# Expert results read back by batch during the last eight tiles, with two DRAINs on GpSimd in the first expert block

## Chip, cores and metric

The kernel runs on one core of a Trainium2 chip. The metric is the device time of one execution in microseconds (us), lower is better; three runs of the kernel before are known, and one further execution was profiled.

## What is computed

Four layers stand behind each other on x of shape (4, 512, 128), each added to its input (the reference, cut):

```python
x = x + attention(layernorm(x))
x = x + ffn(layernorm(x))          # 8 experts, the best two of each token
x = x + spectral_block(layernorm(x))   # a convolution by FFT, gates, a GELU layer
x = x + ffn(layernorm(x))
def ffn(x):
    logits = einsum('btd,ed->bte', x, Wr)
    topk_vals, topk_idx = top_k(softmax(logits), 2)
    router_weights = topk_vals / topk_vals.sum(-1)
    h = silu(einsum('btd,efd->btef', x, W1)); y = einsum('btef,edf->bted', h, W2)
    return einsum('bte,bted->btd', gate, y)   # gate: router_weights at the two experts
```

## The kernel before

Tokens lie in 16 tiles of 128 rows, four to a batch (TPB = GT = 4, four batches). The program has two blocks, each with one hand-written stream of instructions for each engine: `attention` (attention and the first expert layer) and `ssm` (the spectral layer and the second expert layer). Between them every semaphore of the first block is cleared and all engines meet at a barrier (L103, L104). Nothing is reordered: an engine that waits holds all that stands behind it in its stream, and a DMA is issued by the engine in whose stream it stands (SyncE's and GpSimd's in the expert layers).

**An expert layer** (class `Router`, class `Experts`). The router picks two experts for each row. GpSimd scatters each row twice into `xs_dram`, in a list for each expert (L461, 64 indirect DMAs in both layers together). VectorE's `plan` (L311) turns the counts of rows into 39 slot tiles of 128 rows, and for each an expert and a place in DRAM. It runs three times: after two batches it plans tiles 0 to 8, after three tiles 9 to 16, after all four tiles 17 to 38 (`FIRST`, `STAGES`). For one slot tile the steps are: SyncE loads its rows (L590); TensorE transposes (L563); VectorE copies the expert's first weights (L523); TensorE multiplies (L571); ScalarE does the SiLU (L553); TensorE multiplies by the second weights (L582); VectorE copies y out of PSUM (L537, L539); GpSimd scatters the 128 rows of y to `ys_dram`, each to its token's place (L597). These are spread over five steps of the loop `over_slot_tiles`: in step i VectorE copies the weights of tile i and y of tile i - 3, GpSimd scatters tile i - 4. The tiles 24 to 35 are a loop in the program, the others are written out. There are four buffers for y.

**After the 39 tiles.** SyncE waits until every scatter has landed (L603) and reads the results back, eight loads of 256 KB, two for a batch (L607). VectorE computes the two gates of each token (L350) with ScalarE's exponential (L389); ScalarE scales the first results (L613), GpSimd adds them to x (L620), VectorE multiplies and adds the second (L627). In the second block SyncE stores x batch by batch (L633).

**The start of `ssm`.** VectorE takes mean and variance of each batch (L1687, L1690), GpSimd the inverse root for two norms at once (L1929 to L1932, a power), VectorE normalizes (L1698), TensorE transposes (L2102) and multiplies, ScalarE applies sigmoids (L2038), GpSimd normalizes once more for the residual (L1939) and multiplies the forget gates (L1947), on which VectorE's `turn_back` (L1713) waits.

## Time and profile before

| | us |
|---|---|
| median of 3 runs | 667.75 |
| the three runs | 662.71, 667.75, 669.26 |
| the profiled execution | 662.25 |
| its span, first to last instruction | 660.5 |
| busy in the span: TensorE matmul, VectorE, GpSimd, ScalarE | 513.6, 379.6, 318.8, 251.0 |

The profile shows the profiled execution alone. Times in its rows count from the start of its span. PE is TensorE, PEld its weight loads, DVE VectorE, ACT ScalarE, POOL GpSimd, SPq the stream of SyncE; L539 is line 539 of the kernel before.

### The profile page before, as it was taken

The numbers are of one execution on the slowest core, as the hardware profiler recorded it, in microseconds if no ns is written. First come the engines' busy times: TensorE is split into PE (matmuls) and PEld (weight loads), VectorE is DVE, ScalarE is ACT, GpSimd is POOL, SyncE is SP. The second block draws the span as 40 slices with busy tenths as digits, with TensorE's granted clock in tenths as the row PEclk, the third lists the DMA queues.
The fourth block names the chain that finished last, engine by engine and source line by source line (L and its number), as shares of the span: only waits on it lengthen the run. The fifth ranks groups of instructions, "written<-read, shape, count | busy, mean of one in ns | idle before, by whom it ended". The sixth has DMA issues, their size and how long they took to land. (4 is left out here: it accounts for less than half of the span.)

```text
span 660.5 us, 12206 instructions
## 1 busy us (share of the span) xinstructions
PE 513.6 (78%) x3527; PEld 359.0 (54%) x3528; DVE 379.6 (57%) x1248; ACT 251.0 (38%) x518; POOL 318.8 (48%) x373
## 2 busy tenths in 40 slices
PE   2998999999999757577991189899879555969950
PEld 1444555545444247577990044544657354969950
DVE  3787988878877536333443548741975654424423
ACT  1233777676667422123447033101032221324433
POOL 1454379642563742643444485046244656424543
PEclk9998999999989788799996589999998967899985
DMA  6167032144121033233435000000000122222225
GB/s 184 47 177 216 5 107 74 55 120 137 46 77 42 30 96 77 73 98 100 112 101 139 2 0 0 1 0 1 0 1 21 37 65 58 57 74 67 67 67 160
DMA packets 46520, 46.11 MB, mean 70 GB/s; under 512 B 8661, under 2 KB 39952, under 8 KB 46320
## 3 DMA queue, kind: packets, MB, share of 16 engines
q1 hardware_dynamic: 37968, 31.48, 18.3%
q0 software_dynamic: 4544, 9.35, 4.2%
q10 hardware_dynamic: 3952, 4.59, 2.1%
q8 instruction: 28, 0.46, 0.3%
q14 instruction: 28, 0.23, 0.1%
HBM read 31.68 MB, written 15.12 MB: 71 GB/s over the span
## 5 line engine op out<-in xcount | busy, mean ns | idle before, releaser
L1237 ACT ACTIVATE store<-ps 128x512 f32<-128x512 f32 x160 | 90.5, 595 | 45.7 <-PE ps L814 41.3
L1030 DVE TENSOR_REDUCE at_mx<-ps 128x1 f32<-128x512 f32 (+1 forms) x128 | 73.2, 616 | 16.8 <-PE ps L801 14.4
L461 POOL DMA_INDIRECT expert_rows<-r_rows,r_sloti x64 | 63.0, 984 | 39.8 <-DVE r_sloti L310 22.9
L799 PE MATMUL ps<-at_hats 72*128 72x512 bf16 (+3 forms) x256 | 69.6, 309 | 5.7 <-DVE at_mx L1030 4.0
L597 POOL DMA_INDIRECT expert_results<-at_vall x39 | 37.3, 957 | 54.2 <-DVE at_vall L539 28.4
L1321 POOL TENSOR_SCALAR_AFFINE_SELECT store<-store 128x512 f32<-128x512 f32 x64 | 38.9, 633 | 49.8 <-ACT store L1237 49.5
L814 PE MATMUL ps<-at_hats 74*128 74x512 bf16 (+3 forms) x256 | 61.3, 303 | 1.4 <-ACT store L1237 1.1
L597 POOL DMA_INDIRECT expert_results<-store x39 | 37.3, 958 | 47.0 <-issue 23.4
L831 PE MATMUL ps<-store,at_vext 128*32 128x128 f32 (+3 forms) x512 | 50.1, 470 | 2.5 <-ACT at_oT_more L1205 2.5
L801 PE MATMUL ps<-c_mask_q_bf,c_ident_bf 128*128 128x128 bf16 x256 | 50.9, 224 | 0.0
L582 PE MATMUL ps<-moe_w,at_hats 128*128 x312 | 44.7, 290 | 6.6 <-issue 5.4
L582 PE MATMUL ps<-moe_w,store 128*128 x312 | 44.8, 291 | 6.3 <-ACT store L553 6.3
L571 PE MATMUL ps<-at_vall,at_hats 128*128 128x128 f32 x312 | 45.2, 292 | 1.5 <-ACT at_vall L547 0.9
L571 PE MATMUL ps<-store 128*128 128x128 f32 x312 | 45.2, 292 | 1.6 <-DVE store L523 1.3
L582 PEld LDWEIGHTS ps<-moe_w,store 128*128 128x128 f32 x312 | 41.2, 206 | 6.8 <-issue 6.7
L582 PEld LDWEIGHTS ps<-moe_w,at_hats 128*128 128x128 f32 x312 | 41.0, 205 | 7.2 <-issue 7.1
L799 PEld LDWEIGHTS ps<-at_hats 72*128 72x128 bf16 x256 | 25.5, 100 | 33.9 <-DVE at_mx L1030 20.5
L571 PEld LDWEIGHTS ps<-at_vall,at_hats 128*128 128x128 f32 x312 | 41.7, 208 | 2.0 <-ACT at_vall L547 1.9
L571 PEld LDWEIGHTS ps<-store 128*128 128x128 f32 x312 | 41.7, 208 | 1.9 <-issue 1.9
L523 DVE COPY at_hats<-moe_w 128x512 f32 x39 | 17.1, 438 | 42.3 <-PE ps L571 29.6
L523 DVE COPY store<-moe_w 128x512 f32 x39 | 17.7, 455 | 36.6 <-PE ps L571 33.8
L553 ACT ACTIVATE at_hats<-ps 128x512 f32<-128x512 f32 x39 | 23.3, 597 | 35.2 <-PE ps L571 24.3
(313 smaller groups left out, 1057.2 us busy)
## 6 DMA issues: line engine op xcount, KB each, us to landing
at_hats<-parts SPq DMA_DIRECT2D x48, 96.0 KB
at_hats<-parts SPq DMA_DIRECT2D x16, 288.0 KB
moe_w<-moe_w_dram SPq DMA_DIRECT2D x8, 512.0 KB, 4.7
store<-ssm_tables_dram SPq DMA_DIRECT2D x35, 86.0 KB
at_vall<-expert_rows SPq DMA_DIRECT2D x39, 64.5 KB
store<-expert_rows SPq DMA_DIRECT2D x39, 64.5 KB
at_hats<-expert_results SPq DMA_DIRECT2D x8, 256.0 KB, 5.3
sm_gates<-expert_results SPq DMA_DIRECT2D x8, 256.0 KB, 5.2
```

Of the source, the lines that this page charges most:

```text
L461: pool.indirect_dma_start(self.xs_dram[:, :], bass.IndirectOffsetOnAxis(self.sloti[:, n, k:k + 1], 0), self.rows[:, k, n, :], None).then_i ...
L523: dve.tensor_copy(self.w1[:, u % 2, :], self.mw["w1"][:, bass.ds(w, DFF)]).then_inc(self.s_w1, 1)
L571: mm = pe.matmul(self.psH(u + 1)[:, f * P:(f + 1) * P], self.w1[:, (u + 1) % 2, f * P:(f + 1) * P], self.xgT[:, (u + 1) % 2, :], start=Tru ...
L582: mm = pe.matmul(self.psY(u), self.hT[:, u % 2, f * P:(f + 1) * P], self.mw["w2"][:, bass.ds(w + f * P, P)], start=(f == 0), stop=(f == FT ...
L597: pool.indirect_dma_start(self.ys_dram[:, :], bass.IndirectOffsetOnAxis(self.targeti[:, u:u + 1], 0), self.y[:, u, :], None).then_inc(self ...
L799: pe.matmul(bankA(n)[:, col:col + (t + 1) * P], hatq[0:MROW, slot, h, t * P:(t + 1) * P], hatk[0:MROW, slot, h, 0:(t + 1) * P], start=True ...
L801: mm = pe.matmul(bankA(n)[:, col + t * P:col + (t + 1) * P], c["ident_bf"][:, :], c["mask_q_bf"][:, :], start=False, stop=True, skip_group ...
L814: mm = pe.matmul(bankB(n)[:, col:col + WIDTH[t]], hatk[0:KROWS, slot, h, t * P:(t + 1) * P], hatq[0:KROWS, slot, h, t * P:S], start=True, ...
L831: mm = pe.matmul(bankO[32 * h:32 * h + 32, t * P:S], vext[:, t, HG * g + h, :], pt[:, u % 2, chunk, col:col + WIDTH[t]], start=(t == 0), s ...
L1030: m = dve.tensor_reduce(mx[:, u % 2, t, h:h + 1], bankA(n)[:, 0:(t + 1) * P], AX.X, ALU.max)
L1237: act.activation(pt[:, u % 2, j // 2, S * (j % 2):S * (j % 2 + 1)], bankB(n), ACT.Exp).then_inc(s_e, 1)
L1321: pool.affine_select(out=own, in_=own, compare_op=ALU.is_ge, fill=0.0, base=0, pattern=[[0, HG], [1, P]], channel_multiplier=-1).then_inc( ...
```

## The change

Of the 39 slot tiles the last eight hold, after the change, rows of the last batch alone. `plan` gets a second list for each expert: stage 2 (tiles 17 to 38) first finishes the tiles that hold rows of the first three batches and then takes the rest, and `BEGUN` (31) is the number of tiles after which no row of the first three batches is left. So the plan of tiles 17 to 38 works on 16 lists instead of 8, and the plan of tiles 9 to 16 leaves a further count.

The readback is a class `Results`. SyncE waits for the first 31 scatters alone, loads three batches, then waits for all 39. VectorE makes both multiply-adds of a batch, between its last steps of the loop. GpSimd's adds and ScalarE's scalings go. In the first block the last batch isn't read back: `ssm` loads it at its start into a buffer of its own (`late`), ScalarE scales it and VectorE adds it, between the first gates. The moments of batches 0 and 1 and the inverse root of batch 0 move from `ssm` into the first block (class `Norms`), one power for each norm. The gates move from the end to step 20 of the loop, and their exponential to GpSimd, as e to a power. Two `pool.drain()` stand in GpSimd's stream of the first block, ahead of steps 20 and 37. In `ssm` stores of x are issued by ScalarE, the last one in two halves by SyncE and ScalarE. The setup of the decay moves to the start of attention, but for its last three VectorE instructions, which follow the gates.

```diff
+BEGUN = FIRST[-2] + (2 * STAGE_GROUPS[-2] * GT * P - FIRST[-2] * P + NE * (P - 1)) // P
     def plan(self, dve, s):
+        n, lists = FIRST[s + 1] - FIRST[s], 2 * NE if s == STAGES - 1 else NE
...
+            ch.did(dve.tensor_copy(tiles[:, 0:NE], taken[:, NE:2 * NE]))
+        elif s == STAGES - 2:
+            ch.did(dve.tensor_scalar(self.begun[:, :], total, 1.0 / P, 0.49609375, ALU.mult, ALU.add))
...
+        ch.link(dve.tensor_tensor(passed, bc(upto, n, 1), bc(place, lists, 2), ALU.is_le))
+        ch.link(dve.tensor_reduce(eid, passed, AX.X, ALU.add))
+        ch.link(dve.tensor_tensor(passed, passed, bc(change, n, 1), ALU.mult))
+        if last:
+            ch.link(dve.tensor_scalar(self.second_half[:, 0:n], eid, float(NE), float(NE), ALU.is_ge, ALU.mult))
+            ch.link(dve.tensor_tensor(eid, eid, self.second_half[:, 0:n], ALU.subtract))
...
+    def exponentials(self, pool):
+        pool.wait_ge(self.s_gap, 1)
+        pool.tensor_tensor(self.egap[:, :], self.c["euler"][:, :], self.gap[:, :], ALU.pow).then_inc(self.s_egap, 1)
...
+class Results:
...
+    def load(self, sp, g):
+        for k in range(2):
+            r0 = k * NT * P + g * GT * P
+            sp.dma_start(self.of(k, g), self.ys_dram[r0:r0 + GT * P, :].rearrange("(t p) d -> p t d", p=P)
+                         ).then_inc(self.s_res[k][g], 16)
+
+    def add(self, dve, g, k):
+
+        done = (self.s_sum, self.s_out)[k]
+        dve.wait_ge(self.s_res[k][g], 16)
+        if k:
+            dve.wait_ge(self.s_sum, GT * (g - self.first + 1))
+        for t in range(GT):
+            n = g * GT + t
+            dve.scalar_tensor_tensor(self.x[:, n, :], self.of(k, g)[:, t, :], self.gate[:, k, n:n + 1],
+                                     self.x[:, n, :], ALU.mult, ALU.add).then_inc(done, 1)
```

VectorE's stream in `attention`, from the plan of tiles 17 to 38 to its end:

```diff
-            over_slot_tiles(dve, lambda i, u: experts.vector(dve, i, u), begin=9)
+            router.gaps(dve)
+            for i in range(9, 20):
+                expert(i)
             router.gates(dve)
-            turns.vector_setup(dve)
-            experts.add_second(dve)
+            turns.importance_and_decay(dve)
+            over_slot_tiles(dve, lambda i, u: experts.vector(dve, i, u), NSLOT, begin=20)
+            results = experts.combined
+            results.combine(dve, 0)
+            expert(NSLOT)
+            results.settle(dve, 0)
+            norms.moments(dve, 0)
+            expert(NSLOT + 1)
+            results.add(dve, 1, 0)
+            expert(NSLOT + 2)
+            results.add(dve, 1, 1)
+            results.settle(dve, 1)
+            norms.moments(dve, 1)
+            results.combine(dve, 2)
```

GpSimd's stream there, with the two DRAINs:

```diff
-            over_slot_tiles(pool, lambda i, u: experts.results(pool, i, u), NSLOT + 4, begin=11)
-            experts.add_first(pool)
+            for i in range(11, 16):
+                expert(i)
+            router.exponentials(pool)
+            for i in range(16, 20):
+                expert(i)
+            pool.drain()
+            over_slot_tiles(pool, lambda i, u: experts.results(pool, i, u), NSLOT - 2, begin=20)
+            pool.drain()
+            for i in range(NSLOT - 2, NSLOT + 4):
+                expert(i)
+            norms.inverse_root(pool, 0, 1)
```

SyncE's there:

```diff
-            experts.load_results(sp)
+            experts.scattered(sp, BEGUN)
+            for g in range(NG - 1):
+                experts.combined.load(sp, g)
+            experts.scattered(sp, NSLOT)
```

SyncE's in `ssm`:

```diff
+            late.load(sp, B - 1)
...
             sp.wait_ge(s_x2, B)
-            experts.load_results(sp)
-            experts.store(sp, out)
+            experts.scattered(sp, BEGUN)
+            for g in range(NG - 1):
+                experts.combined.load(sp, g)
+            experts.scattered(sp, NSLOT)
+            experts.combined.load(sp, NG - 1)
+            experts.store(sp, out, NG - 1, range(0, GT // 2))
+            experts.stored(sp, NG + 1)
```

GpSimd's at the start of `ssm`:

```diff
-            for b in range(B):
-                inverse_roots(b)
+            norms.inverse_root(pool, 1, 1)
+            norms.inverse_root(pool, 2, 1)
+            norms.inverse_root(pool, 0, 0)
             residual(0)
+            norms.inverse_root(pool, 3, 1)
+            forget_turns(0)
+            norms.inverse_root(pool, 1, 0)
             residual(1)
-            forget_turns(0)
+            norms.inverse_root(pool, 2, 0)
+            forget_turns(1)
             residual(2)
-            forget_turns(1)
+            norms.inverse_root(pool, 3, 0)
             residual(3)
             forget_turns(2)
```

ScalarE's in `ssm`, the first gates and the end:

```diff
+            late.scale(act, B - 1, 0)
+            gate(0)
+            late.scale(act, B - 1, 1)
+            gate(1)
             affine(1)
-            for i in range(4):
+            for i in range(2, 6):
                 gate(i)
...
-            router.gap_exponentials(act)
-            act.wait_ge(router.s_gate, 1)
-            experts.scale_first(act)
+            for g in range(NG - 1):
+                experts.store(act, out, g)
+            experts.store(act, out, NG - 1, range(GT // 2, GT))
```

At the end of the loop in the first block, VectorE's stream before (at_hats holds weights and results, at_vall y and its targets, x the running sum):

```order
L537 CAST at_vall<-at_vall 128x1
L539 COPY at_vall<-ps 128x128
L352 TENSOR_TENSOR r_gap<-r_top 128x16
L354 TENSOR_SCALAR r_gap<-r_egap 128x16
L355 RECIPROCAL r_gate<-r_gap 128x16
L356 TENSOR_TENSOR r_gate<-r_gate,r_egap 128x16
L1572 TENSOR_REDUCE tu_col<-tu_fi_row 128x1
L1574 TENSOR_SCALAR tu_col<-tu_col 128x1
L1576 RECIPROCAL tu_col<-tu_col 128x1
L1578 TENSOR_SCALAR tu_col<-tu_col 128x1
L1580 TENSOR_TENSOR tu_col<-tu_col 128x1
L627 SCALAR_TENSOR_TENSOR x<-at_hats,r_gate,x 128x128 x16
```

and after the change (L504 is the multiply-add, L601 the copy of y):

```order
L504 SCALAR_TENSOR_TENSOR x<-at_hats,r_gate,x 128x128 x8
L592 COPY at_vall<-at_vall 128x1
L599 CAST at_vall<-at_vall 128x1
L601 COPY at_vall<-ps 128x128
L1690 BN_STATS nm_stats<-x 128x6 x4
L1693 BN_AGGR nm_mv<-nm_stats 128x2 x4
L599 CAST at_vall<-at_vall 128x1
L601 COPY at_vall<-ps 128x128
L504 SCALAR_TENSOR_TENSOR x<-at_hats,r_gate,x 128x128 x4
L599 CAST at_vall<-at_vall 128x1
L601 COPY at_vall<-ps 128x128
L504 SCALAR_TENSOR_TENSOR x<-at_hats,r_gate,x 128x128 x4
```

Multiply-adds and moments stand between the last three copies of y, the gates and the setup are gone from here. Eight multiply-adds more and the moments of batch 1 follow these rows.

At the start of `ssm`, VectorE's stream before:

```order
L1687 BN_STATS sm_stats<-x 128x6 x4
L1690 BN_AGGR sm_mv<-sm_stats 128x2 x4
L1687 BN_STATS sm_stats<-x 128x6 x4
L1690 BN_AGGR sm_mv<-sm_stats 128x2 x4
L1698 TENSOR_SCALAR sm_arena<-x,sm_mv,sm_rstd 128x128 x4
```

and after the change (L526 adds the late batch):

```order
L1812 TENSOR_SCALAR sm_arena<-x,nm_mv,nm_rstd 128x128 x4
L1690 BN_STATS nm_stats<-x 128x6 x4
L1693 BN_AGGR nm_mv<-nm_stats 128x2 x4
L1812 TENSOR_SCALAR sm_arena<-x,nm_mv,nm_rstd 128x128 x4
L1919 TENSOR_SCALAR sm_half_scale<-store 128x1
L1920 MEMSET sm_arena 128x1
L526 TENSOR_TENSOR x<-x,sm_fu 128x512
L1817 SCALAR_TENSOR_TENSOR sm_gates<-ps,sm_gates 128x128
```

The block now opens with the normalization itself, and the late batch's first add stands ahead of the first use of a gate.

## Rows read from the trace of the kernel before

**Rows 1.** Busy time of each engine in three stretches where TensorE has no work.
```profile
core 0: us, PE busy (x) PEld busy (x) DVE busy (x) ACT busy (x) POOL busy (x), PEclk, DMA share, GB/s
348.90:366.10 17.20, 0.00 (x0) 0.00 (x0) 8.16 (x25) 10.15 (x27) 6.78 (x6) 0.62 0.47 130
...
641.00:654.60 13.60, 0.00 (x0) 0.00 (x0) 6.44 (x16) 5.11 (x16) 5.20 (x4) 0.50 0.71 198
654.60:660.50 5.90, 0.00 (x0) 0.00 (x0) 0.00 (x0) 0.00 (x0) 0.00 (x0) 0.50 0.26 79
```

**Rows 2.** Timeline, 349 to 366 us: start, duration, instruction, idle time and releaser.
```profile
349.89 0.21 DVE L356 TENSOR_TENSOR r_gate<-r_gate,r_egap 128x16 f32<-128x16 f32 x1
349.90 0.95 POOL L597 DMA_INDIRECT expert_results<-at_vall  x1 [0.30 <-issue]
...
352.25 5.77 SPq L607 DMA_DIRECT2D at_hats<-expert_results  x8
...
355.48 1.26 ACT L613 ACTIVATE at_hats<-at_hats,r_gate 128x128 f32<-128x128 f32 x4
...
358.20 1.14 DVE L627 SCALAR_TENSOR_TENSOR x<-at_hats,r_gate,x 128x128 f32<-128x128 f32 x4 [4.84 <-POOL x L620]
...
365.67 0.34 DVE L627 SCALAR_TENSOR_TENSOR x<-at_hats,r_gate,x 128x128 f32<-128x128 f32 x1
```

**Rows 3.** Timeline, 371 to 377 us, the start of the second block.
```profile
371.68 0.87 DVE L1687 BATCH_NORM_STATS2 sm_stats<-x 128x6 f32<-128x128 f32 x4 [5.67 <-PEq L104]
...
373.05 0.23 POOL L1929 TENSOR_SCALAR sm_std<-sm_mv 128x4 f32<-128x4 f32 x1 [8.77 <-DVE sm_mv L1690]
...
373.64 1.67 POOL L1932 TENSOR_TENSOR sm_rstd<-sm_std,c_minus_half 128x8 f32<-128x8 f32 x1
...
375.34 1.12 DVE L1698 TENSOR_SCALAR sm_arena<-x,sm_mv,sm_rstd 128x128 f32<-128x128 f32 x4 [1.21 <-POOL sm_rstd L1932]
...
376.61 1.09 PE L2102 MATMUL ps<-c_ident,sm_arena 128*128 128x128 f32 x4 [28.06 <-DVE sm_arena L1698]
```

**Rows 4.** Timeline, 340 to 349 us, the last slot tiles of the first block.
```profile
340.57 0.02 SPq L590 DMA_DIRECT2D at_vall<-expert_rows  x1
...
343.88 0.29 DVE L539 COPY at_vall<-ps 128x128 f32<-128x128 f32 x1 [0.23 <-PE ps L582]
...
345.77 0.29 DVE L539 COPY at_vall<-ps 128x128 f32<-128x128 f32 x1 [1.46 <-PE ps L582]
...
346.46 2.08 PE L582 MATMUL ps<-moe_w,at_hats 128*128 x16
...
346.85 0.95 POOL L597 DMA_INDIRECT expert_results<-at_vall  x1 [0.94 <-DVE at_vall L537]
...
348.59 0.29 DVE L539 COPY at_vall<-ps 128x128 f32<-128x128 f32 x1 [0.68 <-PE ps L582]
```

**Rows 5.** Timeline of GpSimd, 385 to 422 us.
```profile
396.90 1.32 POOL L1947 TENSOR_TENSOR sm_arena<-sm_fgt,store 128x256 f32<-128x256 f32 x2 [2.62 <-ACT sm_gates L2039]
...
404.39 1.56 POOL L1947 TENSOR_TENSOR sm_arena<-sm_fgt,store 128x256 f32<-128x256 f32 x2 [1.65 <-ACT sm_gates L2039]
```

**Rows 6.** Timeline, 638 to 655 us, the end of the kernel.
```profile
638.61 0.96 POOL L597 DMA_INDIRECT expert_results<-store  x1 [0.30 <-issue]
...
641.00 5.42 SPq L607 DMA_DIRECT2D sm_gates<-expert_results  x8
...
649.23 5.30 DVE L627 SCALAR_TENSOR_TENSOR x<-sm_gates,r_gate,x 128x128 f32<-128x128 f32 x12 [1.24 <-POOL x L620]
```

**Rows 7.** Timeline: a plan of 22 tiles on VectorE, a power on GpSimd.
```profile
276.84 0.35 DVE L335 TENSOR_TENSOR r_passed<-r_tiles_upto,c_slot_tile 1x176 f32<-1x176 f32 x1
...
135.26 1.05 POOL L365 TENSOR_TENSOR r_rstd<-r_std,c_minus_half 128x4 f32<-128x4 f32 x1
```

**Rows 8.** Waits from 530 to 640 us: total us, times, longest.
```profile
ACT store L547 <- DMA expert_rows<-r_rows,r_sloti: 7.4, 1, 7.4
...
ACT store L553 <- DMA expert_rows<-r_rows,r_sloti: 5.5, 1, 5.5
```

More of the change, by code:

```diff
@@ new lines, in plan @@
+        ch.link(dve.tensor_scalar(whole, total, 1.0 / P, 0.49609375 if last else -0.49609375, ALU.mult, ALU.add))
+        ch.link(dve.tensor_scalar(whole, whole, ROUND, ROUND, ALU.add, ALU.subtract))
+        if s:
+            ch.did(dve.tensor_tensor(change, tiles, taken[:, 1:lists + 1], ALU.subtract))
+            ch.link(dve.tensor_tensor(tiles, tiles, taken[:, 0:lists], ALU.subtract))
+        else:
+            change = tiles
+        ch.link(dve.tensor_tensor_scan(upto, c["one"][0:1, 0:lists], tiles, 0.0, ALU.mult, ALU.add))
@@ L1092, in _ @@
             router.start(dve)
+            turns.importance(dve)
             for u in range(2):
@@ L1811, in _ @@
             ch.link(dve.memset(pw[:, 0:1], 1.0))
-            for i in range(4):
-                concept(i)
+            late.add_scaled(dve, B - 1, 0)
+            concept(0)
+            normalize(2)
+            concept(1)
+            late.add_scaled(dve, B - 1, 1)
+            concept(2)
+            dve.wait_ge(late.s_out, 1)
+            norms.moments(dve, 3)
+            concept(3)
+            normalize(3)
             turn_back(0)
```

258 lines of the change are left out of this document (144 added, 114 removed).

## The prediction

> **What bounds the kernel now.** I read the windows first, then the chain of waits backward from the end, and took the timeline wherever that chain left TensorE. TensorE is busy for 513.6 of 660.5 us, so the question is where it has nothing to do. Two stretches stand out, one behind each expert layer [rows 1]: from 348.9 to 366.1 no matmul runs and VectorE, ScalarE and GpSimd are busy for 8.2, 10.2 and 6.8 of 17.2 us; from 641.0 to 654.6 the same, and after 654.6 no engine works at all, only a store is under way.
>
> The timeline of the first shows a chain in single file [rows 2]: the last y is scattered at 349.90, SyncE sees it landed at 352.25 and starts eight loads, the first data is used at 355.48 (3.2 later), ScalarE, GpSimd and VectorE hand the batches on, and the last add ends at 366.01. VectorE's next instruction comes 5.67 later, behind the barrier and the clearing of semaphores [rows 3]. The new block then spends 371.68 to 375.34 on moments and an inverse root before it normalizes, and TensorE returns at 376.61 after 28 us. The end of the kernel repeats it [rows 6]: scatter 638.61, loads 641.00, last add 654.53, end of the span 660.5.
>
> In the loop itself TensorE runs without a gap, a slot tile each 1.89 us (343.88 to 345.77 [rows 4]); VectorE waits 1.46 for it there and GpSimd 0.94. The change fills those waits.
>
> **The change part by part.** The sum is made against the profiled execution, 662.25 (span 660.5 and 1.75 around it).
>
> *A. The end of the first expert layer.* SyncE issues the last tile's load at 340.57 [rows 4]. Tile 36 is scattered at 346.85, so tile 30, six steps of 1.89 earlier, at 335.5, and it has landed by 337.9 (a scatter takes 2.35 from its start to SyncE's next step, 349.90 to 352.25 [rows 2]). So the order of SyncE's own stream, not the wait for 31 tiles, starts the loads, at about 341. The first lands 3.2 later at 344.2; the others follow at 0.72 (eight issues in 5.77) to 1.3 (256 KB at the 198 GB/s of [rows 1]), I take 1.0: the sixth at 349.4.
>
> VectorE's stream, from the copy of tile 35's y, which ends at 344.17: 24 multiply-adds at 0.285 (four in 1.14 [rows 2]) are 6.84; three steps with a y at 0.45 (the copy 0.29 and the small casts ahead of it) are 1.35; two moments at 1.37 (371.68 to 373.05 [rows 3]) are 2.74; the wait for the first data and the hops between dependent instructions 0.65. It ends at 355.75. What is queued behind the adds are the last three y: the last is copied at 350.7 instead of 348.88, its scatter starts at 351.7 and has landed at 354.05; GpSimd's inverse root behind it (0.23 and 1.05) ends at 354.1. TensorE's last tile needs the y of tile 36, copied at 347.2 instead of 346.06, and its own two last products run to 348.54 [rows 4]: at most 0.7 there, hidden by VectorE's later end. So VectorE is last, and the gain is 366.01 - 355.75 = **10.3**. If the loads come at 1.3 the third batch is there at 350.7, still before its adds.
>
> *B. The start of the next block.* The 5.67 stay. The first normalization no longer waits for moments and root: 375.34 - 371.68 = **3.7** gained.
>
> *C. The first gates.* SyncE's late load starts with the block, so the first result is there 3.2 after the start, ScalarE scales it in 1.3 (as at 355.48, four in 1.26), VectorE adds it. VectorE does not need it before the third batch, but its moments of batch 3 now stand behind the third use of a gate, and GpSimd waits for them within its stream: I put that at some 13 us after the start, GpSimd idle for 4 of these. Seven roots of 1.4 replace four of 2.26. Behind GpSimd stand the residual and the forget gates, for which VectorE waits; there GpSimd had 2.62 and 1.65 to spare [rows 5], together 4.27, about what is lost. I take 0.5 more; bounds: 1.65 less (ScalarE's first gate now stands ahead of the second batch, and TensorE waits for it less) and 2.0 more.
>
> *D. The end of the kernel.* By the same count as in A the last y is 1.8 later and its scatter 1.7, so the loads of the last batch start at 642.7, the data is there at 645.9 and 646.9, four adds end at 648.05 instead of 654.53 [rows 6]. Stores of batch 2 are under way beside them, 0.5 more; the last store is half as long, I give it 0.3 of the 5.9 [rows 1]. Gain **6.3**.
>
> *E. What the loop pays.* The plan of tiles 17 to 38 has four instructions over 352 instead of 176 elements, at most 0.35 more each [rows 7], and three more at 0.21 (the form of 349.89 [rows 2]); the plan ahead has two more: at most 2.4 in a layer, with the weight copy of a later tile queued behind it. GpSimd's power: 1.05 for four columns [rows 7], 1.67 for eight [rows 3], so 2.9 for 16, estimated on that line. It delays scatters by some 2, and four y buffers against a landing of 2.35 hide that; at most 2. The gates and the decay at step 20, six instructions of some 0.25 ahead of a weight copy: at most 1.5. No row shows a DRAIN between two scatters. Between nothing (GpSimd idles 0.94 there) and a wait for the scatter ahead to land (2.35 - 0.94 = 1.4), two of them at most 2.8, once; I take nothing, since what is late on GpSimd has the four buffers. An earlier start of something could not come of it. Together between 0 and 14.6; I take **2.0**, one in each layer, for the plans, as they are the part nearest to the path.
>
> One rule of the Trainium skill speaks against D. The last scatter starts beside VectorE's instruction with two SBUF inputs at 349.89 and takes its usual 0.95 [rows 2]. The page "SBUF — State Buffer", section "SBUF: two separate sides", says that a DMA from GpSimd's queue has its descriptors written by GpSimd's cores, which are locked out of the port they share with VectorE while VectorE runs certain instructions. By that rule a run of four adds (1.14) could hold up the last scatter, and the sum would lose 1.1; by the row it loses nothing, and I follow the row.
>
> The sum: -10.3 - 3.7 + 0.5 - 6.3 + 2.0 = -17.8, so 662.25 becomes 644.5. The median of the runs, 667.75, lies 5.5 above the profiled execution, but one run of three (662.71) stands beside it. I forecast **646**, the sum and a part of that distance.
>
> **Rivals.** *VectorE becomes the bound.* It now carries every add. Beside GpSimd's adds twelve took 5.30, 0.44 each [rows 6], against 0.285 alone. For this speaks that GpSimd's scatters and power run beside the new adds; against it the 0.21 at 349.89. At 0.44, 24 adds in the first layer cost 3.7 more and 16 in the second 2.5; with E at 7 instead of 2 the gain falls to 6.6: 655.7.
>
> *Slower: the readback stalls the loop.* In the second layer, while GpSimd issues its scatters of rows one behind the other, ScalarE sits idle for 7.4 and 5.5 us, put down to these DMAs [rows 8]. Should 1.5 MB of readback beside the scatters of y do the same in the last eight tiles, each layer loses 12.9: +25.8 - 17.8 = +8.0, 670.3. It decides from 17.8, so a stall in one layer alone isn't enough. Against it: here a scatter comes each 1.89 us and GpSimd rests between, and in the loop tile loads and scatters run beside each other with no such wait.
>
> *More than the sum.* If the plans hide behind TensorE (E is 0) and C comes out at its lower bound, the gain is 17.8 + 2.0 + 2.15 = 22: 640.3.
>
> *It doesn't do what it says.* Were a row of the first three batches left after 31 tiles, the loads would be too early and nothing slower; the count is fixed in the program, so time can't show it. It gets no chance of its own.
>
> **How the numbers follow.** Forecast 0.64 (its own range 640 to 652, from the bounds of C, the half of E and the distance to the median), VectorE as the bound 0.14, slower 0.06, more 0.16. The range 637 to 657 takes in all but the slower case and the outer parts of the others. A measurement here can tell about 1% from no change, 661.1 downward and 674.4 upward; the runs shown already spread by 6.5. Faster: 0.64, 0.14 and 0.16 less 0.02 for the outer part of the second: 0.92. Same 0.04 and slower 0.04: that 0.02, and the slower case, whose +8.0 is 1.2% of the profiled execution and so may fall on either side of the bound.
>
> **What would show it.** In the profile after: VectorE's last add of the first layer some 11.6 after the copy of tile 35's y, and before the barrier nothing later than it (A); VectorE's first instruction of the next block is the normalization, some 5.7 after (B); the first forget gates of batches 1 and 2 start some 22 and 32 us after it, as before or up to 2 later (C); two loads after the last scatter and some 5.4 from their issue to the last add (D); a plan of tiles 17 to 38 below 4.5 us where nothing stalls it, and TensorE at 1.89 a tile through steps 16 to 24 (E). The forecast is wrong if the first add starts later than 346 on this clock, if GpSimd holds back `turn_back` by more than 3 us, or if the interval of tiles 31 to 38 is above 2.3 us.

## Result and the profile after

The changed kernel takes 645.66 us (median of 10 runs, 638.76 to 652.08) against 666.59 for the kernel before in the same comparison: a ratio of 0.9664, 95% interval 0.9624 to 0.9704, so faster by 3.4%. The forecast was 646. Its steps did not all come out: three were off by 4 to 8 us each, one in favour of the change and two against it. Medians are over all runs of a kernel; a ratio and its interval leave out the slower executions, those more than 1.5% above the kernel's fastest, to which the profiled one after belongs.

The profiled execution after took 649.17 (span 647.4, clock 0.902). The two profiles thus lie 13.1 apart where the medians lie 20.9 apart: that of before was 4.3 below its median, that of after 3.5 above. Within the pair of profiles the 13.1 split like this, stage by stage:

| stage, from one event to the next | before | after | difference | predicted |
|---|---|---|---|---|
| start to the end of the first layer's last product | 348.55 | 356.15 | +7.6 | E, half of +2.0 |
| to VectorE's last add there | 17.46 | 5.82 | -11.6 | A, -10.3 |
| to the first normalization of the next block | 9.33 | 1.60 | -7.7 | B, -3.7 |
| to the sixth product of the first spectrum (line 2137, after it 2276) | 44.2 | 49.1 | +5.0 | C, +0.5 |
| to the end of the second layer's last product | 217.7 | 220.1 | +2.3 | E, half of +2.0 |
| to the end of the span | 23.27 | 14.63 | -8.6 | D, -6.3 |

One pair of profiles doesn't settle the size of every stage. Other profiles of the same code differ by 3 us and more in the first, the fourth and the fifth row, and part of that is TensorE's granted clock, as the experiments show.

Windows of the kernel after, for the stretches of [rows 1]:

```profile
core 0: us, PE busy (x) PEld busy (x) DVE busy (x) ACT busy (x) POOL busy (x), PEclk, DMA share, GB/s
356.15:361.97 5.82, 0.01 (x1) 0.00 (x0) 5.64 (x26) 0.00 (x0) 3.52 (x5) 0.82 0.11 35
632.77:642.80 10.03, 0.00 (x1) 0.00 (x0) 5.62 (x22) 0.00 (x0) 2.43 (x3) 0.68 0.44 128
642.80:647.40 4.60, 0.00 (x0) 0.00 (x0) 0.00 (x0) 0.00 (x0) 0.00 (x0) 0.50 0.20 59
```

VectorE is now busy in 5.64 of the 5.82 us behind the last product; before, no engine was busy in more than 60% of that stretch. The timeline of the same place, up to the first matmul of the next block, against [rows 2 to 4]:

```profile
348.38 3.22 SPq L493 DMA_DIRECT2D at_hats<-expert_results  x6
...
351.69 0.29 DVE L601 COPY at_vall<-ps 128x128 f32<-128x128 f32 x1 [1.43 <-PE ps L644]
...
351.90 2.37 DVE L504 SCALAR_TENSOR_TENSOR x<-at_hats,r_gate,x 128x128 f32<-128x128 f32 x8
...
358.21 1.00 POOL L659 DMA_INDIRECT expert_results<-at_vall  x1 [0.31 <-issue]
...
359.62 2.35 DVE L504 SCALAR_TENSOR_TENSOR x<-at_hats,r_gate,x 128x128 f32<-128x128 f32 x8
...
363.57 1.11 DVE L1812 TENSOR_SCALAR sm_arena<-x,nm_mv,nm_rstd 128x128 f32<-128x128 f32 x4 [1.60 <-PEq L105]
...
364.83 1.08 PE L2239 MATMUL ps<-c_ident,sm_arena 128*128 128x128 f32 x4 [8.68 <-DVE sm_arena L1812]
```

The last add ends 10.0 after the copy of tile 35's y (351.98 to 361.97), and VectorE idles 1.60, not 5.67, before the normalization. Where those 4 us went isn't in this view: instructions that only a sequencer executes don't count as busy and don't stand in the timeline. They stand in the list of a source line. Here are GpSimd's DRAINs, first the two block ends of the kernel before (lines 654 and 1594), then those of after: the two that were added, and the two block ends. After the count stand the duration in ns (shortest, median, longest) and the start in us:

```profile
L654 POOLq DRAIN  x1: 7264/7264/7264, 362.9 to 362.9; - x1
L1594 POOLq DRAIN  x1: 7311/7311/7311, 651.9 to 651.9; - x1
```

```profile
L1402 POOLq DRAIN  x1: 5179/5179/5179, 307.9 to 307.9; - x1
L1404 POOLq DRAIN  x1: 3209/3209/3209, 344.8 to 344.8; - x1
L694 POOLq DRAIN  x1: 1642/1642/1642, 359.5 to 359.5; - x1
L1716 POOLq DRAIN  x1: 7151/7151/7151, 634.5 to 634.5; - x1
```

Before, GpSimd's last add ended at 364.28, but its DRAIN went on until 370.18; VectorE, done at 366.01, stood at the barrier for it. After, the DRAIN of the block's end is over at 361.16, ahead of VectorE's last add. At the kernel's end it was the same: SyncE saw its last store at 657.04, and the barrier waited for GpSimd's DRAIN until 659.18. After, GpSimd has no adds, its DRAIN starts at the last scatter and ends at 641.67, long before the store (645.98).

The price stands in the loop. GpSimd's timeline around the first added DRAIN (which isn't shown; it runs from 307.92 to 313.10), with ScalarE and TensorE behind it:

```profile
308.14 0.96 POOL L659 DMA_INDIRECT expert_results<-at_vall  x1 [4.56 <-DVE at_vall L601]
313.91 0.96 POOL L659 DMA_INDIRECT expert_results<-at_vall  x1 [4.80 <-DVE at_vall L601]
315.17 0.96 POOL L659 DMA_INDIRECT expert_results<-at_vall  x1 [0.30 <-issue]
316.43 0.96 POOL L659 DMA_INDIRECT expert_results<-at_vall  x1 [0.30 <-issue]
317.82 0.96 POOL L659 DMA_INDIRECT expert_results<-at_vall  x1 [0.43 <-issue]
...
319.74 0.60 ACT L615 ACTIVATE at_hats<-ps 128x512 f32<-128x512 f32 x1 [2.69 <-PE ps L633]
...
320.47 1.15 PE L644 MATMUL ps<-moe_w,at_hats 128*128 x8 [2.02 <-ACT at_hats L615]
```

The 4.80 us are put down to VectorE, whose y had been there since 310.07: a releaser that had long been done means that something else held the engine. Four scatters then come one behind the other, and TensorE loses 2.02 waiting for ScalarE, which began at 319.74 although the product that it needed had ended at 316.44 (not shown).

The end of the kernel, against [rows 6]:

```profile
634.81 1.00 POOL L659 DMA_INDIRECT expert_results<-store  x1 [0.30 <-issue]
637.22 0.95 SPq L493 DMA_DIRECT2D sm_gates<-expert_results  x2
640.41 2.38 DVE L504 SCALAR_TENSOR_TENSOR x<-sm_gates,r_gate,x 128x128 f32<-128x128 f32 x8 [4.19 <-DMA sm_gates<-expert_results]
```

### The profile page after: what moved, and what is told of

The parts are those of the page before. It is cut to its first block and busy times, and to the rows that moved or that the text cites. A ratio compares the mean times of both kernels' runs of the same rounds, so it can differ in the third digit from the quotient of the medians.

```text
span 647.4 us, 12218 instructions
## 1 busy us (share of the span) xinstructions
PE 525.7 (81%) x3527; PEld 366.8 (57%) x3528; DVE 381.4 (59%) x1284; ACT 237.3 (37%) x488; POOL 318.8 (49%) x372
## 5 line engine op out<-in xcount | busy, mean ns | idle before, releaser
L659 POOL DMA_INDIRECT expert_results<-at_vall x39 | 38.7, 992 | 57.7 <-DVE at_vall L601 41.4
L659 POOL DMA_INDIRECT expert_results<-store x39 | 38.3, 981 | 45.9 <-DVE store L601 27.9
L644 PE MATMUL ps<-moe_w,at_hats 128*128 x312 | 46.9, 299 | 8.2 <-ACT at_hats L615 7.4
L633 PE MATMUL ps<-at_vall,at_hats 128*128 128x128 f32 x312 | 46.7, 298 | 2.6 <-issue 1.1
L644 PEld LDWEIGHTS ps<-moe_w,at_hats 128*128 128x128 f32 x312 | 42.5, 211 | 9.3 <-issue 8.8
L633 PE MATMUL ps<-store 128*128 128x128 f32 x312 | 45.7, 293 | 1.9 <-DVE store L585 1.5
L633 PEld LDWEIGHTS ps<-at_vall,at_hats 128*128 128x128 f32 x312 | 42.6, 212 | 3.8 <-ACT at_vall L609 1.9
L633 PEld LDWEIGHTS ps<-store 128*128 128x128 f32 x312 | 41.6, 208 | 2.6 <-issue 2.4
L585 DVE COPY at_hats<-moe_w 128x512 f32 x39 | 16.7, 428 | 43.4 <-PE ps L633 25.2
L615 ACT ACTIVATE at_hats<-ps 128x512 f32<-128x512 f32 x39 | 23.3, 597 | 36.2 <-PE ps L633 19.1
L1068 DVE TENSOR_REDUCE at_mx<-ps 128x2 f32<-128x512 f32 (+1 forms) x48 | 32.4, 688 | 6.4 <-PE ps L842 6.2
```

The source lines that it names most:

```text
L633: mm = pe.matmul(self.psH(u + 1)[:, f * P:(f + 1) * P], self.w1[:, (u + 1) % 2, f * P:(f + 1) * P], self.xgT[:, (u + 1) % 2, :], start=Tru ...
L644: mm = pe.matmul(self.psY(u), self.hT[:, u % 2, f * P:(f + 1) * P], self.mw["w2"][:, bass.ds(w + f * P, P)], start=(f == 0), stop=(f == FT ...
L659: pool.indirect_dma_start(self.ys_dram[:, :], bass.IndirectOffsetOnAxis(self.targeti[:, u:u + 1], 0), self.y[:, u, :], None).then_inc(self ...
L1068: m = dve.tensor_reduce(mx[:, u % 2, t, h:h + len(chunk)], bankA(n).rearrange("p (h c) -> p h c", h=len(chunk)), AX.X, ALU.max)
```

## The experiments

The kernel before ran again beside each group; its medians there were 659.29 (the first four below), 658.85 (the next three), 664.58 (three more) and 666.92 (the last two), so ratios to it are compared, not times across groups.

**The changed kernel again.**

> The changed kernel a second time, beside the next three on the same chip, to see how much of its profile repeats. Readings of the first profile: the loop of the first expert layer ended 7.6 us later than before (last product 355.9 against 348.3), the handover to the next block took 1.60 instead of 5.67, the end of the kernel was 8.6 shorter. If the drains cost the loop something by themselves, tile 24 of the first layer again starts some 4 us behind tile 23 (as 317.2 to 321.5) and the last six tiles again take 2.0 more than six times 1.89. If the 7.6 was chance, the loop of this profile runs at 1.89 through these tiles. Median 645 to 647, ratio 0.962 to 0.970.

643.91 us, ratio 0.9769 (0.971 to 0.9829). Tile 24 again started 4.6 behind tile 23 (315.0 to 319.6), and the handover was 1.6. The stall shows more clearly here, as ScalarE and VectorE stand still through the four held-up scatters:

```profile
312.14 0.96 POOL L659 DMA_INDIRECT expert_results<-at_vall  x1 [4.80 <-DVE at_vall L601]
313.19 1.06 PE L633 MATMUL ps<-at_vall,at_hats 128*128 128x128 f32 x8
...
315.93 0.95 POOL L659 DMA_INDIRECT expert_results<-at_vall  x1 [0.30 <-issue]
...
317.85 0.60 ACT L615 ACTIVATE at_hats<-ps 128x512 f32<-128x512 f32 x1 [4.07 <-remote]
317.94 0.43 DVE L585 COPY at_hats<-moe_w 128x512 f32 x1 [4.37 <-remote]
```

In the program the SiLU (L615) and the copy of weights (L585) wait only for products of TensorE, the last of them over at 314.25, and neither touches a y buffer. So a lack of y buffers isn't what holds TensorE here; what holds the two engines isn't shown.

The tiles from 26 on ran at 1.89 (325.0 for tile 26, 347.7 for tile 38), so the loss there in the first profile, most of it ahead of the second DRAIN (344.80), isn't that DRAIN's. The second DRAIN's price came later here: it ended 3.90 behind the scatter ahead, VectorE waited 2.67 before it copied tile 37's y, and from the last product to the last add it took 7.29 in place of 5.82.

**Without the DRAINs.**

```diff
-            pool.drain()
             over_slot_tiles(pool, lambda i, u: experts.results(pool, i, u), NSLOT - 2, begin=20)
-            pool.drain()
```

> The changed kernel without its two explicit DRAINs. Theory (a DRAIN on GpSimd takes about 0.083 us for each indirect DMA since the last one: 5.90 for 71, 4.00 for 48, 0.56 for 6): the DRAIN at the end of the block again has 71 to clear and ends some 5.9 us after GpSimd's root, so VectorE's first instruction of the next block starts 5 to 6.5 us behind its last add instead of 1.60; in exchange the loop of the first layer loses its stall at tile 24 and the late loads of tiles 33 to 36, 3 to 4.5 us earlier at its last product. The two about cancel: median between 2 less and 2 more than the changed kernel's. Rival (the handover is short because GpSimd no longer adds and VectorE ends last): it stays at 1.6 without the DRAINs, and the time falls by what the loop gets back, 3 to 5 us, to 641 to 643.

645.64, ratio 0.9796 (0.9739 to 0.9853): no difference from the changed kernel that can be told. The stall at tile 24 is gone (tiles 22 to 27 at 1.9 each) and the handover is back:

```profile
358.57 2.35 DVE L504 SCALAR_TENSOR_TENSOR x<-at_hats,r_gate,x 128x128 f32<-128x128 f32 x8
...
366.99 0.19 POOL L1702 TENSOR_SCALAR nm_std<-nm_mv 128x4 f32<-128x4 f32 x1 [7.44 <-POOLq L105]
367.01 1.12 DVE L1810 TENSOR_SCALAR sm_arena<-x,nm_mv,nm_rstd 128x128 f32<-128x128 f32 x4 [6.09 <-PEq L105]
```

```profile
L694 POOLq DRAIN  x1: 6984/6984/6984, 358.5 to 358.5; - x1
```

GpSimd's root ends at 359.55, its DRAIN at 365.45, and VectorE starts 1.56 behind that. The rival, by which the handover is short because GpSimd no longer adds, falls.

**The kernel before with the DRAINs**, the same lines at the same steps in both layers.

> The kernel before with the same two DRAINs at the same two steps, in both expert layers, and nothing else. Theory: the handover of the first layer falls from 5.67 to about 1.5 behind VectorE's last add (GpSimd's DRAIN at the block's end has 6 left, 0.6 us, and ends before VectorE does); at the end of the kernel GpSimd's DRAIN no longer ends last and the span ends some 2 us sooner behind SyncE's last store; each loop pays 2 to 4.5 us for it. Net between 3 less and 3 more than before, ratio 0.995 to 1.005. Rival (DRAINs cost the loop nothing): 4 + 2 = 6 less, ratio 0.991. Rival (the DRAINs don't shorten the handover): 4 to 9 more, ratio 1.006 to 1.013.

664.02, ratio 1.0099 (1.0053 to 1.0144): slower by 1%, more than expected. The number lies in the range of the second rival, but its mechanism, a handover that isn't shortened, falls. The handover did what the theory says (VectorE's wait 1.54 in place of 5.67, the DRAIN 1926 ns), and so did the end (21.3 in place of 23.3 behind the last product). But the stretch to the second layer's last product took 4.0 more, and the next block gave most of the handover back: a lead of 4.4 at its first matmul was 0.5 in its first spectrum. That second loss is TensorE's clock. Windows of that stage, from the first normalization to the first spectrum, of the kernel before and of this one, whose code is the same there:

```profile
375.34:419.50 44.16, 37.35 (x129) 20.07 (x130) 31.12 (x90) 13.37 (x41) 27.92 (x34) 0.91 0.00 1
```

```profile
370.95:419.00 48.05, 41.30 (x129) 22.17 (x130) 32.86 (x95) 13.37 (x41) 27.86 (x34) 0.83 0.00 1
```

The same 129 matmuls keep TensorE busy 3.95 longer, and the stage is 3.89 longer: the granted clock fell to its lower level twice (384.0 to 387.5 and 414.8 to 418.2), in the kernel before not once behind its first 8.3 us. TensorE's last waits ahead of the second fall are the same in both profiles (0.65 and 2.04), so what decides whether the clock falls isn't shown. The runs say that DRAINs alone cost this kernel more time than they bring; how much of it the DRAINs cost by themselves and how much the clock, one profile doesn't tell.

**Readback behind the last scatter**, in both layers, the adds behind the last y.

```diff
-            experts.scattered(sp, BEGUN)
+            experts.scattered(sp, NSLOT)
...
-            experts.scattered(sp, NSLOT)
```

> The changed kernel with its readback moved back: in both layers SyncE loads every batch only after the last scatter, and VectorE adds them after its last y. Adds, moments, roots, plan, powers, gates and DRAINs stay as changed. If the early readback is what shortens the first layer's end (step A of the prediction, -10.3 together with the adds on one engine), VectorE's last add comes 2.4 + 3.2 us and some 8 to 10 of loads and adds behind the last scatter, the stretch from the last product to that add grows from 6 to some 14, and the end of the kernel grows by 5 to 7: the time rises by 12 to 16, to 658 to 662. If the adds on VectorE alone are the gain (no handing on from ScalarE to GpSimd to VectorE), it rises by less than 6. The loop itself gains at most 1, as no y step stands behind an add.

660.06, ratio 1.0017 (0.998 to 1.0054), 16.1 above the changed kernel beside it. From the last product to VectorE's last add it is 16.79 in place of 5.82:

```profile
357.69:374.48 16.79, 0.00 (x1) 0.00 (x0) 9.40 (x41) 0.08 (x1) 3.15 (x4) 0.64 0.37 105
```

The gain of A and D is the early start, not the adds on one engine alone: with all of the other edits, but without it, the kernel is as slow as before.

**The DRAINs where GpSimd is idle**: one behind the router's last root, one behind the scatter of tile 14, none later.

```diff
             router.inverse_root(pool, 3)
+            pool.drain()
...
-            for i in range(16, 20):
+            for i in range(16, 19):
                 expert(i)
             pool.drain()
-            over_slot_tiles(pool, lambda i, u: experts.results(pool, i, u), NSLOT - 2, begin=20)
-            pool.drain()
-            for i in range(NSLOT - 2, NSLOT + 4):
-                expert(i)
+            expert(19)
+            over_slot_tiles(pool, lambda i, u: experts.results(pool, i, u), NSLOT + 4, begin=20)
```

> The changed kernel with its two DRAINs at places where GpSimd waits anyway: one right after the last root of the router, where it then sat idle for 6.6 (249.2 to 255.8), one after the scatter of tile 14, where it sat idle for 4.6 (303.6 to 308.1), and none behind. Theory (0.083 us for each indirect DMA since the last DRAIN): the first ends some 2 to 3 after the root, the second (some 23 DMAs) some 2 after its scatter, so both are over before the next y; the end of the block has some 24 left, 2.0 us behind GpSimd's root, so VectorE starts the next block some 2.5 to 3 behind its last add instead of 1.60. The stall at tile 24 and the late loads behind the second DRAIN go: 2.5 to 4.5 less in the loop, 1 more at the handover. Median 2 to 4 below the changed kernel's 643.9: 640 to 642. Rival (a DRAIN between scatters hurts wherever it stands, as the queue must run empty): no better than the changed kernel, 643 to 646, with a new stall behind tile 14.

637.53, ratio 0.9648 (0.9592 to 0.9704). The first ends 2.05 behind the root, the second 2.40 behind its scatter, the block's own 2.04 behind GpSimd's last root, and VectorE starts 2.24 behind its last add. There is no stall at tile 24. The ratio alone settles no gain over the changed kernel, whose own is 0.9664, 0.9769 and 0.9663 in three comparisons.

**The residual of batch 1 early** in the next block.

```diff
             residual(0)
+            norms.inverse_root(pool, 1, 0)
+            residual(1)
             norms.inverse_root(pool, 3, 1)
             forget_turns(0)
-            norms.inverse_root(pool, 1, 0)
-            residual(1)
```

> The changed kernel with one part of GpSimd's order in the next block changed: the root and the residual of batch 1 (1.3 and 3.3 us) stand before the root of batch 3, in the 4.45 us in which GpSimd waited for the moments of batch 3. Theory (step C was mis-sized because GpSimd became the engine that VectorE waits for there): VectorE's waits for the forget gates (2.56 and 3.90 before the turns back of batches 1 and 2) shrink to some 1.2 and below 1, the third turn back comes 3 to 4 sooner after the first normalization (35.0 in the changed kernel, 33.4 in the kernel before), and the lead over the kernel before, which falls from 11.8 to 6.8 between the first transpose and the first spectrum of the changed kernel's profile, falls by 2 or less. Median 2 to 4 less: 640 to 642. Rival (ScalarE's gates, which now stand between the scaling of the last batch, are what is late): GpSimd waits for ScalarE instead, the third turn back comes less than 1 sooner and the median stays within 1.5 of 643.9.

642.09, ratio 0.9728 (0.9672 to 0.9785): inside the spread of the changed kernel. VectorE's wait before the second turn back fell from 2.56 to 1.16, that before the third stayed at 3.89. The order was wrong in another place too.

**Both of these edits.**

> Both of the two edits in one kernel. They lie in different stretches, so the gains should add: 4 to 8 below the changed kernel's 643.9, at 636 to 640. If the first stretch of the next block swallows what the loop gains (as it did with the lead of the kernel before with DRAINs, 4.4 at its start and 0.5 at its first spectrum), the sum is 2 or more short of the two gains.

639.74, ratio 0.9657 (0.9594 to 0.972): no better than the DRAINs moved alone; the wait before the third turn back is still 3.91.

**The gates behind the loop**, on top of the DRAINs in idle stretches.

```diff
-            router.gates(dve)
-            turns.importance_and_decay(dve)
             over_slot_tiles(dve, lambda i, u: experts.vector(dve, i, u), NSLOT, begin=20)
             results = experts.combined
+            turns.importance_and_decay(dve)
+            router.gates(dve)
```

> The kernel with the DRAINs in GpSimd's idle stretches, and the gates and the decay (six instructions of VectorE) moved from step 20 of the first layer's loop to behind it, ahead of the adds. Theory (two scatters one right behind the other leave the loop in a rhythm of pairs, 1.3 and 2.6 apart in place of 1.89 each, in which ScalarE and VectorE start some 1.2 late at every second tile; the gates' 1.3 us on VectorE are what brings the first pair at tiles 17 and 18, 311.28 and 312.54 in the profile of that kernel): scatters of tiles 17 to 30 come each 1.89, the loop gets 1.5 to 2 sooner to tile 33, and the gates, which now run where VectorE waits for the first load, cost at most 1. Median 0 to 2 below 637.5. Rival (the pairs come from GpSimd's power or from the pads ahead, not from the gates): pairs are there all the same, and the time is between 0 and 1.5 above 637.5.

The whole time doesn't show it: 642.39, ratio 0.9679 (0.9638 to 0.9719). The loop does. With the gates at step 20 (the kernel with the DRAINs moved) GpSimd's scatters come in pairs, and at every second tile VectorE and ScalarE start late together:

```profile
319.25 1.03 POOL L659 DMA_INDIRECT expert_results<-at_vall  x1 [1.68 <-DVE at_vall L601]
...
320.59 0.96 POOL L659 DMA_INDIRECT expert_results<-at_vall  x1 [0.30 <-issue]
...
322.09 0.29 DVE L601 COPY at_vall<-ps 128x128 f32<-128x128 f32 x1 [1.35 <-PE ps L644]
322.12 0.28 ACT L609 ACTIVATE at_vall<-ps 128x128 f32<-128x128 f32 x1 [1.51 <-PE ps L625]
...
323.17 1.02 POOL L659 DMA_INDIRECT expert_results<-at_vall  x1 [1.62 <-DVE at_vall L601]
...
324.50 0.96 POOL L659 DMA_INDIRECT expert_results<-at_vall  x1 [0.30 <-issue]
```

With the gates behind the loop the scatters of tiles 17 to 35 come each 1.9 (312.68, 314.58, 316.47 and so on to 346.81). The start of tile 17 to that of tile 38 took, by kernel: before 40.2; changed 46.4, 45.8 and 45.7 in three profiles; without DRAINs 43.8; DRAINs in idle stretches 43.7, 44.0 and 44.2; gates behind the loop as well 41.5, 41.6 and 41.0. The kernel with the residual early, whose loop is that of the changed kernel, took 43.6. That odd value and a part of the others is the clock: windows from tile 17 to tile 19, of the changed kernel and of the kernel before:

```profile
303.94:309.58 5.64, 5.64 (x34) 5.55 (x35) 1.39 (x7) 1.75 (x4) 0.96 (x1) 0.70 0.39 101
```

```profile
303.49:307.34 3.85, 3.85 (x34) 3.85 (x35) 1.41 (x7) 1.75 (x4) 0.61 (x1) 1.00 0.37 86
```

These two tiles took 3.85 at the full clock in three profiles (before, residual early, the second one with all edits) and 5.5 to 6.3 in the other eleven, among them the kernel before with DRAINs; so this part isn't the change's. From tile 19 to tile 38 the kernels lie apart: before 36.3; changed 40.7, 40.4 and 40.2, and 39.7 with the residual early; without DRAINs 38.3; DRAINs in idle stretches 38.2, 38.5 and 38.7; gates behind the loop as well 36.0, 36.0 and 37.2. So the DRAINs cost the loop some 2 us, and the gates' step another 1.0 to 2.7.

What this kernel gained in the loop it lost in the next block, 49.7 from the first normalization to the first spectrum against 46.9 of the kernel that it builds on. There the two are the same code; the lower clock level lasted 10.2 there, against 3.4.

**The forget gates of batch 2 early**, on top of both edits.

```diff
             residual(2)
+            forget_turns(2)
             norms.inverse_root(pool, 3, 0)
             residual(3)
-            forget_turns(2)
```

> The kernel with both earlier edits (DRAINs in idle stretches, residual of batch 1 early), and in the next block the forget gates of batch 2 ahead of the last root and the residual of batch 3 (1.5 and 3.4 us) on GpSimd. Theory (GpSimd is what VectorE waits for before the third turn back, 3.89 there in both of the last profiles): the wait falls below 0.5, the third turn back comes 3 to 3.9 sooner after the first normalization (33.65 so far, then 30 to 31), and the first spectrum with it by 2 to 3.5. Median 2 to 3.5 below that kernel's 639.7 and below 637.5: 635 to 637. Rival (ScalarE's gates of batch 3 set the first spectrum, and GpSimd waited for them at the fourth batch already, 3.79): the third turn back is sooner, the first spectrum by less than 1, and the time is the same within 1.5.

638.78, ratio 0.9605 (0.9557 to 0.9652). From the first normalization to the sixth product of the first spectrum it takes 43.1, 4.2 less than the kernel that it builds on (47.3); the changed kernel took 49.1, 46.7 and 49.6, the kernel before 44.2 and, with DRAINs, 48.05. First the changed kernel, VectorE's third turn back and the forget gates that it waits for, then this kernel:

```profile
397.13 1.33 POOL L2071 TENSOR_TENSOR sm_arena<-sm_fgt,store 128x256 f32<-128x256 f32 x2
...
398.55 1.29 DVE L1827 TENSOR_TENSOR sm_arena<-ps,sm_arena 128x512 f32<-128x512 f32 x2 [3.90 <-issue]
```

```profile
390.34 1.64 POOL L2070 TENSOR_TENSOR sm_arena<-sm_fgt,store 128x256 f32<-128x256 f32 x2 [0.78 <-ACT sm_gates L2169]
...
392.91 1.27 DVE L1826 TENSOR_TENSOR sm_arena<-ps,sm_arena 128x512 f32<-128x512 f32 x2
```

The wait is gone, and with it the low clock behind it. Windows of the last part of this stretch, of the changed kernel and of this one:

```profile
393.00:412.70 19.70, 15.36 (x48) 9.62 (x49) 13.68 (x37) 3.20 (x11) 7.90 (x10) 0.74 0.00 1
```

```profile
386.00:404.70 18.70, 16.57 (x66) 9.73 (x66) 17.33 (x42) 5.47 (x18) 13.13 (x13) 1.00 0.00 1
```

In the changed kernel the granted clock is at its lower level from 400.8 to 411.0, and the first spectrum's products up to there run at half speed. It falls while TensorE waits 2.61 (398.94 to 401.55) for a gate of VectorE that stands behind the late turn back. The lower level comes back in all nine profiles with these forget gates late, and in none of the three with them early; the kernel before with DRAINs had it without that wait, so the wait isn't its only occasion.

**All of the edits together.**

> All of these edits in one kernel: DRAINs in idle stretches, gates behind the loop, residual of batch 1 and forget gates of batch 2 early. If each does what its theory says, 633 to 636, faster than the changed kernel by 1.2 to 1.7%; if only the DRAINs carry, 637 to 640.

636.09, ratio 0.9562 (0.9505 to 0.9619).

**The changed kernel and that version side by side.**

> The changed kernel a third time, only to have its median on the chip and in the rounds of the next one. 643 to 650, ratio to before 0.966 to 0.977.

> The version with all the edits, beside the changed kernel on the same chip. By the traces it has three gains over it: tiles 17 to 38 of the first layer take 41.5 in place of 46, the third turn back of the next block comes 3 to 4 sooner, and the handover stays within 1 of it. So 7 to 10 below the changed kernel's median of the same call, a ratio to it of 0.984 to 0.989. If the gain of the earlier call was chance, less than 3.

646.05, ratio 0.9663 (0.9597 to 0.9728), and 639.08, ratio 0.9569 (0.9508 to 0.963): 7.0 apart, the low end of what was expected; by the ratios it is some 6, and their intervals still overlap a little. Windows of the changed kernel and of that version: tile 17 to tile 38, last product to last add, first normalization to first spectrum (of the 6.5 that the last is shorter, TensorE's busy time at the higher clock is 5.2):

```profile
310.30:356.30 46.00, 44.41 (x360) 42.99 (x361) 18.00 (x90) 17.73 (x42) 18.30 (x19) 0.96 0.40 105
362.15:367.77 5.62, 0.00 (x0) 0.00 (x0) 5.45 (x25) 0.09 (x1) 3.33 (x5) 0.57 0.11 35
369.38:419.00 49.62, 42.10 (x130) 23.10 (x130) 32.68 (x98) 16.69 (x49) 30.80 (x39) 0.79 0.04 11
```

```profile
302.60:343.90 41.30, 41.03 (x360) 40.46 (x361) 17.66 (x84) 18.36 (x42) 19.18 (x20) 1.00 0.44 116
349.38:355.35 5.97, 0.00 (x1) 0.00 (x0) 5.80 (x27) 0.00 (x0) 3.67 (x5) 0.74 0.10 34
357.58:400.70 43.12, 36.93 (x129) 19.95 (x130) 31.60 (x92) 16.67 (x48) 31.97 (x39) 0.90 0.05 13
```

In the second layer the gates still stand at step 20 and the scatters still come in pairs (1.3 and 2.7 apart); moving them there too wasn't tried.

## Why the forecast came out, and which steps did not

**A held.** Mechanism and size: from the copy of tile 35's y to the last add 10.0, 12.7 and 11.3 us in the three profiles of the changed kernel, where 11.6 were forecast; in the first pair 11.6 gained where 10.3 were. (By the prediction's own terms the sixth load is there at 349.2, not 349.4, which changes nothing.) The loads were not late: the loop was, so in the first profile the data was there when VectorE came to its adds. The sign it named for being wrong, a first add later than 346, did come (351.9), and it came from E, not from the readback. That the early start is the cause is shown by the run without it, 16.1 slower.

**B was too small by 4.0, because of "the 5.67 stay".** The 5.67 were not the price of the barrier. In all fourteen profiles VectorE starts the next block 1.5 to 1.6 behind the later of two events, its own last add and the end of GpSimd's DRAIN. Only in the kernel before and in the one without DRAINs is the second of these far behind the first (4.2 and 4.5).

**C was mis-sized, +0.5 taken, +5.0 measured in this pair.** The term left out TensorE's clock. Of the 5.0, 4.3 are TensorE busy longer with the same 129 matmuls (41.63 against 37.35). The profile of before happened to have this stage at the full clock; against the one with DRAINs (48.05) the three profiles of after lie at -1.4 to +1.6, so the size of C as such stays open. The wait that goes with it is shown. The forget gates of batch 1 started 22.0 after the first normalization, as forecast; those of batch 2 33.6, where 32 was called "as before", though [rows 5] give 404.39 - 375.34 = 29.1. The condition that the prediction named, GpSimd holding a turn back by over 3 us, was met (3.90). The prediction weighed GpSimd's idle time in sum, 4.27; what counted was the order, with a root and two residuals ahead of these gates. With that order mended, on top of the residual's, the stage takes 43.1, 42.6 and 43.2, below both profiles of before's code.

**D held in mechanism and was 2.3 too small, because of what it left out.** From the last product to SyncE's last store 13.2 in place of 19.8, 6.6 gained where 6.3 were forecast; from issue to last add 5.6 (forecast 5.4). The other 2.0 are GpSimd's DRAIN again: the prediction read "only a store is under way" behind 654.6, and a DRAIN ran there too.

**E was mis-sized, +2.0 taken, +9.9 in this pair of profiles**, inside the 0 to 14.6 that it gave as bounds. The plans, which it charged, cost little: the comparison over 352 elements took 0.51 for 0.35 [rows 7], the whole plan 4.4 (below 4.5, as forecast), and tiles 12 to 16 were within 1 of before. Of the first layer's 7.6, 1.8 are the clock from tile 17 to 19; 4.4 come from there to tile 38, where TensorE did not keep the 1.89 a tile that E named. By the runs without DRAINs (38.3) and with the gates moved too (36.0 to 37.2) that is some 2 for the DRAINs and 1 to 2.7 for the gates' step. The DRAINs it took at nothing "since what is late on GpSimd has the four buffers". They held GpSimd for 4.00 and 2.02 behind the scatter ahead, and while the scatters held up by the first then ran in a row, ScalarE and VectorE stood; TensorE waited for ScalarE, not for a buffer of y. The gates on VectorE, charged at up to 1.5 once, set off the pairs. A further 1.0 lies between tile 38 and the last product, which waits for a y behind the adds (0.7 in A's count); it is 4.94 with the readback late, 5.84 with it early, 4.87 before. The second layer's 2.3 lie inside the spread of that stage, 214.7 to 223.5 in the profiles with the changed code. GpSimd's power took 2.93 (estimated 2.9). The third sign for being wrong, over 2.3 a tile from 31 to 38, did not come (2.19).

So in these profiles A, B and D gained 7.6 more than forecast and C and E lost 12.4 more, of which 6.1 are TensorE's clock; that would give 649.2, the time of the profiled execution. The ten runs of after have their median 3.5 below that one, and so at the forecast. That errors of this size came out at the forecast is luck as much as sum. That the two DRAINs in the changed kernel make no difference that can be told (643.91 with them, 645.64 without) is why an error about them could stay without effect on the time.

**Rivals.** VectorE did not become the bound: eight adds took 2.35 to 2.38, 0.30 each. The readback did not stall the loop: with it moved behind the last scatter, tiles 17 to 38 took 46.8, no less than the 45.7 to 46.4 of the changed kernel. "More than the sum" (640.3) asked for C at its lower bound and E at nothing, and both went the other way; the version with all of the edits got below it (636.09 and 639.08) by edits to the stretches of these two.

The rule of the Trainium skill cited there (page "SBUF — State Buffer", section "SBUF: two separate sides") left room for a run of adds to hold up a scatter by the run's length. Scatters beside runs of adds at 352.78 and 356.82 took 1.09 each, against 0.95 alone: 0.14, so the row decided rightly here.

## What to carry to other kernels

Before pricing a barrier, list the sequencer instructions of the line that ends the block, with their durations: a long DRAIN on one engine makes the barrier late, and neither the busy times nor the timeline show it. A cost of that kind can be paid earlier, where its engine is idle for at least that long; here it cost the loop some 2 us where scatters were due. When an engine gains a step, look at which consumer waits for what stands behind it in its stream; idle time in sum says little. Before the size of a stage is read from one pair of profiles, compare TensorE's busy time and granted clock over the same matmuls: here the clock alone moved a stage of 44 us by 3.9 with the code unchanged.

## What was not expected of the hardware

GpSimd's DRAIN took, counted from the end of its last operation: 5.87 to 5.90 us with 71 indirect DMAs since the last DRAIN, 4.00 (3.98 once) with 48, 2.04 to 2.05 with 24, 0.56 with 6; some 0.083 each, whatever the DMAs wrote and however long ago they had landed. All of them have 128 rows, so whether DMAs or rows count stays open. With few DMAs and right behind a scatter in the loop it was longer than that: 2.02 to 3.90 with 17, 2.3 to 2.5 with 23; what the 3.90 waited for wasn't settled. (The 4.00 with 48 also stands right behind a scatter, without such a surplus.)

Two scatters 1.3 apart leave the loop in a rhythm of pairs that holds for ten tiles and more, with VectorE, ScalarE and SyncE's instructions late at once by some 1.1. With the gates moved it is gone, and the kernel before fell into it behind its first DRAIN, without gates there; but the changed kernel ran once without pairs, so neither must set it off. It costs 1.0 to 2.7 us from tile 19 to 38 (38.2 to 38.7 against 36.0 to 37.2). What makes the engines late together is not shown, and the stop of 4.1 to 4.4 through four scatters in a row may be the same thing.
